# Shared expert fused with the second normalisation, ten of its tiles inside attention

**Profiler page.** How to read it: one execution, slowest core, us unless ns; L and a number is a source line. 1 busy time by engine, 2 the same in 40 slices (tenths; PEclk the granted TensorE clock), 3 DMA queues, 4 the chain that set the end, 5 groups by cost and what they waited for, 6 DMA issues and landing times.

```text
span 862.5 us, 14623 instructions; the slowest of 8 cores (839.8 to 862.5 us)
## 1 busy us (share of the span) xinstructions
PE 644.0 (75%) x4067; PEld 288.3 (33%) x4067; DVE 384.3 (45%) x590; ACT 322.5 (37%) x424; POOL 341.7 (40%) x404
## 2 busy tenths in 40 slices
PE   0332577498588889988788597909888898999884
PEld 0332232222222222222244253404344354444441
DVE  5144456268224556776187842202333233333332
ACT  0403253366366545675424132202222232332321
POOL 2000516208300123344104572203777666565654
PEclk9999867679778655676599799958999999999998
DMA  9996199858950377989958999973999988687786
GB/s 216 255 336 193 22 176 254 118 147 185 265 70 3 76 198 188 228 183 215 239 178 190 194 219 235 208 175 76 149 145 152 134 131 121 112 134 113 112 122 84
DMA packets 72617, 141.25 MB, mean 164 GB/s; under 512 B 9408, under 2 KB 36512, under 8 KB 72544
## 3 DMA queue, kind: packets, MB, share of 16 engines
q0 software_dynamic: 47040, 62.43, 51.9%
q1 hardware_dynamic: 24192, 77.61, 28.2%
q10 hardware_dynamic: 1312, 0.28, 0.2%
HBM read 130.57 MB, written 41.42 MB: 199 GB/s over the span
## 4 chain that ended last, share of the span: by engine, by line
DMA 33%; PE 32%; issue 12%; DVE 12%; ACT 6%; POOL 3%; ACTq 1%; DVEq 0%; POOLq 0%; SPq 0%
DMA y<-yb,idx_s 15%; DMA xg<-h_rows,idx_g 8%; PE sp L930 5%; PE ps L951 5%; DMA wq_in<-wq 4%; PE ps L887 4%; PE sp L1032 3%; DVE acc L1175 2%; DMA q_aug<-bbf 2%; DMA xg<-h_rows 2%; PE ps L964 2%; ACT pT L1607 2%; PE ps L1035 2%; POOL y L758 2%; PE sp L1035 2%
## 5 line engine op out<-in xcount | busy, mean ns | idle before, releaser
L1607 ACT ACTIVATE pT<-sp 128x1024 bf16<-128x1024 f32 (+3 forms) x160 | 140.7, 896 | 119.6 <-PE sp L934 58.6
L758 POOL DMA_INDIRECT y<-yb,idx_s x78 | 123.2, 1579 | 84.8 <-DVE yb L1463 52.6
L1035 PE MATMUL sp<-w,xT 128*128 x624 | 150.1, 384 | 2.6 <-ACT xT L1634 1.5
L1445 DVE TENSOR_TENSOR act_s<-sp,silu_s 128x512 bf16<-128x512 f32 x55 | 38.0, 691 | 171.0 <-PE sp L1035 136.5
L1634 ACT COPY xT<-ps 128x1024 bf16<-128x1024 bf16 x55 | 55.7, 1012 | 131.1 <-PE ps L1025 131.1
L930 PE MATMUL sp<-q_aug,k_aug 33*128 33x512 bf16 (+3 forms) x320 | 73.5, 454 | 34.3 <-DMA q_aug<-bbf 26.4
L1648 ACT ACTIVATE silu_s<-sp 128x512 bf16<-128x512 f32 x55 | 32.8, 597 | 153.8 <-PE sp L1035 103.9
L1463 DVE SCALAR_TENSOR_TENSOR yb<-ps,w_slot,gbv 128x512 f32<-128x512 f32 x78 | 58.6, 751 | 58.5 <-PE ps L1035 38.6
L1035 PEld LDWEIGHTS sp<-w,xT 128*128 128x128 bf16 x624 | 59.9, 99 | 70.8 <-issue 17.4
L1035 PE MATMUL ps<-w,actT 128*128 x312 | 77.5, 393 | 1.1 <-ACT actT L1640 1.1
L951 PE MATMUL ps<-pT,va 128*32 128x512 bf16 (+3 forms) x320 | 73.5, 457 | 0.0
(11 more groups left out here) (204 smaller groups left out, 896.3 us busy)
## 6 DMA issues: line engine op xcount, KB each, us to landing
wm<-wmod SPq DMA_DIRECT2D x48, 512.0 KB, 10.1
xr<-x SPq DMA_DIRECT2D x16, 512.0 KB, 16.7
w<-w_up POOLq DMA_DIRECT2D x64, 128.0 KB, 9.4
w<-w_down POOLq DMA_DIRECT2D x64, 128.0 KB, 11.3
xw<-x SPq DMA_DIRECT2D x16, 512.0 KB, 7.1
y<-xw SPq DMA_DIRECT2D x16, 512.0 KB, 7.2
w<-w_gate POOLq DMA_DIRECT2D x64, 128.0 KB, 5.8
yb<-y SPq DMA_DIRECT2D x10, 512.0 KB, 7.1
```

The lines of the kernel that those rows point to most:

```text
L758: gpsimd.indirect_dma_start(dy_half[:, :], bass.IndirectOffsetOnAxis(ap=idx_s[:, dch, r:r + 1], axis=0), yb[:, t % 2, cols], None, compute ...
L1035: m = pe.matmul(dst, lhsT, w_k[k][:].rearrange("p a b -> p (a b)")[:, bass.ds(place, 512)], start=start, stop=stop)
L1607: act.activation(pT[:, u % 4, :, 0:w], sp[u % 2][:, :, 0:w], ACT.Exp).then_inc(a_exp, 1)
```

**Old kernel.**

| what | value |
|---|---|
| median of three timed runs | 857.5 us (856.27 to 866.83) |
| the profiled execution | 864.06 us; its slowest core's span 862.5 us, the eight cores 839.8 to 862.5 us |
| TensorE matmul busy | 644.0 us, 75% of the span |
| VectorE, ScalarE, GpSimd busy | 384.3, 322.5, 341.7 us |
| HBM traffic | 130.57 MB read, 41.42 MB written |
| the chain that ended last | DMA 33%, TensorE 32%, issue 12%, VectorE 12% |
| matmuls of the scores (L930) | 144 from 300 to 417 us, none from 417 to 560 us |
| longest DMA piece of that chain behind attention | first gather of the routed stage, 26.66 us from 552.55 us |

**Task.**

```python
mod = (silu(c) @ wmod).reshape(8, 6, 1, 1024)
sa, ca, ga, sb, cb, gb = (mod[:, k] for k in range(6))
ga = (2 * (ga >= 0) - 1) * maximum(abs(ga), 0.25)        # gb likewise
h = layernorm(x) * (1 + ca) + sa
x = x + ga * attention(h)         # 2048 tokens, 8 heads, 2 kv heads of 128 from a latent of 32, causal
h = layernorm(x) * (1 + cb) + sb
shared = (silu(h @ W_sg) * (h @ W_su)) @ W_sd            # 1024 -> 512 -> 1024
combine = the two largest of softmax(h @ W_g) over 8 experts, the rest 0
routed = sum_e combine_e * ((silu(h @ W_gate_e) * (h @ W_up_e)) @ W_down_e)
x = x + gb * (shared + routed)
```

**Patch.** The x1 and h2 of a tile stay in SBUF: `xw` and `xTr` get six buffers each, and the shared expert takes its transposed h2 from `xTr` and adds its output to `xw`, which is stored to y once. The loads of h2 and x1 and the separate store of x1 go. Ten shared tiles are placed inside the last chunk of attention, two between the last posts, and four around the routing tables. Silu is built from tanh on ScalarE and two operations of VectorE. The shared expert's weights are loaded in the chunk before; expert weights and routing tables get other places. The scores' matmuls take 64 rows in place of 33 of the same tiles.

```diff
-NX = 4
+NX = 6
...
+def shared(t):
+
+    return [[("sg", t)], [("su", t)], [("sa", t)], [("sd", t, 0), ("sd", t, 1)]]
+
+
+def steps(posts, shares):
 
     s = []
-    for step in range(2 * len(tiles) + 5):
-        for n, i in enumerate(tiles):
-            k = step - 2 * n
-            if 0 <= k < 5:
-                s += post(i)[k]
+    for step in range(2 * NT + 12):
+        for i in posts:
+            if 0 <= step - 2 * i < 5:
+                s += post(i)[step - 2 * i]
+        for t in shares:
+            if 0 <= step - 2 * t - 4 < 4:
+                s += shared(t)[step - 2 * t - 4]
     return s
...
+HELD = 10
...
     f = with_weights(f, loads((12, 13, 14, 15), LOW) + loads((20, 21), LOW))
-    f += [("ldx", 0), ("ldx", 1)] + with_weights(post_run(range(0, 3)), loads((22, 23), LOW) + loads((6, 14), UPP))
-    s += merge(attention(2), f)
-
-    f = with_weights(post_run(range(3, 12)), loads(range(8), LOW) + loads((0,), UPP))
     w = [("lws", 0), ("lws", 1)]
     for n in range(8):
         w += [("wsd", n)] + ([("lws", n + 2)] if n < 6 else [])
-    f = weave(f, w) + loads((12, 13), UPP)
+    f += [("ldx", 0), ("ldx", 1)] + with_weights(weave(steps(range(0, 3), ()), w), loads(range(8), (E,)) + loads((22, 23), LOW))
+    s += merge(attention(2), f)
+
+    f = with_weights(steps(range(3, 12), range(0, HELD)), loads(range(8), LOW[1:])) + loads((12, 13), UPP)
     s += merge(attention(3), f)
     s += [("pv", NU - 2), ("pv", NU - 1), ("nz", 3, 3), ("tail", 0)]
 
 
-    s += [("lh", 0), ("lh", 1), ("lh", 2), ("ly", 0), ("ly", 1), ("ly", 2)]
-    rest = {n: [] for n in range(-1, NT)}
-    for n, i in enumerate(range(12, 16)):
-        for k in range(5):
-            rest[n - 1 + (k + 1) // 2 if k else n - 1] += post(i)[k]
-    s += rest[-1]
-    s.append(("xt", 0))
-    early = loads((20, 21, 22, 4, 5), UPP)
-    late = loads((7, 9, 10, 11, 18, 19, 8, 23, 1, 2, 3), UPP)
-    for t in range(NT):
-        s += shared_tile(t)
-        s += rest[t]
-        if t == 4:
-            s += [("s_a", 0), ("s_b", 0)] + early
-        if t == 5:
-            s += [("s_c", 0), ("s_d", 0)]
-        if t == 7:
-            s.append(("s_e", 0))
-        if t == 8:
-            s.append(("s_f", 0))
-        if t >= 8:
-            s += late[:7]
-            del late[:7]
-    s += [("gat", NT), ("gat", NT + 1), ("xt", NT)]
+    s += with_weights(steps(range(12, 16), (HELD, HELD + 1)), loads((1, 2, 3), UPP))
+    s += [("s_a", 0), ("s_b", 0)] + loads((22, 11, 5), UPP)
+    rest = [sum(shared(t), []) for t in range(HELD + 2, NT)]
+    s += rest[0] + [("s_c", 0), ("s_d", 0)] + loads((0, 6, 14), UPP)
+    s += rest[1] + rest[2] + loads((18, 4, 19), UPP) + rest[3] + [("s_e", 0), ("s_f", 0)]
+    s += loads((20, 17, 21, 7, 9, 10), UPP) + [("gat", 0), ("gat", 1), ("xt", 0)] + loads((8, 23), UPP)
     last = [("w", 7, k) for k in range(24)]
...
-                def store_x1(i):
-                    sync.wait_ge(v_x1, 2 * (i + 1))
-                    sync.dma_start(out=dy[128 * i:128 * (i + 1), :], in_=xw[i % NX][:]).then_inc(d_x1[i % NX], 16)
...
-                def load_h2(t):
-                    k = SLOT[t]
-                    if EARLIER[t]:
-                        sync.wait_ge(p_xt, EARLIER[t][-1] + 1)
-                    elif k < 2:
-                        sync.wait_ge(p_pv, NU)
-                    else:
-                        sync.wait_ge(p_s, NU)
-                    sync.wait_ge(d_h2w[t % 2], 16 * (t // 2 + 1))
-                    sync.dma_start(out=h_rows[k], in_=d_h2[128 * t:128 * (t + 1), :]).then_inc(d_hg[k], 16)
-
-                def load_y(t):
-                    k = SLOT[t]
-                    if EARLIER[t]:
-                        sync.wait_ge(d_y[k], 16 * len(EARLIER[t]))
-                    elif k < 2:
-                        sync.wait_ge(p_tr, 16)
-                    else:
-                        sync.wait_ge(p_pv, NU)
-                    sync.wait_ge(d_x1[t % NX], 16 * (t // NX + 1))
-                    sync.dma_start(out=y_rows[k], in_=dy[128 * t:128 * (t + 1), :]).then_inc(d_yl[k], 16)
-
                 def store_y(t):
-                    k = SLOT[t]
-                    sync.wait_ge(v_y, 2 * (t + 1))
-                    sync.dma_start(out=dy[128 * t:128 * (t + 1), :], in_=y_rows[k]).then_inc(d_y[k], 16)
+                    sync.wait_ge(v_sd, 2 * (t + 1))
+                    sync.dma_start(out=dy[128 * t:128 * (t + 1), :], in_=xw[t % NX][:]).then_inc(d_y[t % NX], 16)
...
-                        rows = slice(64 * hh, 64 * hh + 33)
+                        rows = slice(64 * hh, 64 * hh + 64)
...
+                def shared_gate(t):
+                    if t == 0:
+                        pe.wait_ge(d_ws, 256)
+                    pe.wait_ge(v_xr, t + 1)
+                    b = XB[("sg", t)]
+                    claim(b)
+                    for dc in range(NDC):
+                        m = pe.matmul(ps[b], xTr[t % NX][:, dc, :], w_k[dc][:, phys(E), :], start=(dc == 0), stop=(dc == NDC - 1))
+                    m.then_inc(p_sg, 1)
+                    freed[b] = (v_sg, t + 1)
+
+                def shared_up(t):
+                    b = XB[("su", t)]
+                    claim(b)
+                    for dc in range(NDC):
+                        m = pe.matmul(ps[b], xTr[t % NX][:, dc, :], w_k[8 + dc][:, phys(E), :],
+                                      start=(dc == 0), stop=(dc == NDC - 1))
+                    m.then_inc(p_su, 1)
+                    freed[b] = (v_su, t + 1)
+
+                def shared_transpose(t):
+                    pe.wait_ge(v_su, t + 1)
+                    b = XB[("sa", t)]
+                    claim(b)
+                    for hc in range(4):
+                        m = pe.transpose(psb[b][:, 128 * hc:128 * (hc + 1)], act_h[t % 2][:, 128 * hc:128 * (hc + 1)],
+                                         identb[:])
+                    m.then_inc(p_sa, 1)
+                    freed[b] = (a_sT, t + 1)
+
+                def shared_down(t, dch):
+                    if dch == 0:
+                        pe.wait_ge(a_sT, t + 1)
+                    if t == 0:
+                        pe.wait_ge(g_wsd, 8)
+                    b = XB[("sd", t, dch)]
+                    claim(b)
+                    for hc in range(4):
+                        m = pe.matmul(ps[b], actT_h[t % 2][:, hc, :], w_k[16 + 2 * hc + dch][:, phys(E), :],
+                                      start=(hc == 0), stop=(hc == 3))
+                    m.then_inc(p_sd, 1)
+                    freed[b] = (v_sd, 2 * t + dch + 1)
...
+                def shared_silu(t):
+
+                    k = t % 2
+                    vec.wait_ge(a_th, t + 1)
+                    vec.scalar_tensor_tensor(th[k][:], th[k][:], 1.0, ps[XB[("sg", t)]], ALU.add,
+                                             ALU.mult).then_inc(v_sg, 1)
+
+                def shared_gated(t):
+                    k = t % 2
+                    vec.wait_ge(v_sg, t + 1)
+                    vec.wait_ge(p_su, t + 1)
+                    if t >= 2:
+                        vec.wait_ge(p_sa, t - 1)
+                    vec.scalar_tensor_tensor(act_h[k][:], th[k][:], 0.5, ps[XB[("su", t)]], ALU.mult,
+                                             ALU.mult).then_inc(v_su, 1)
+
+                def shared_add(t, dch):
+                    cols = slice(512 * dch, 512 * (dch + 1))
+                    vec.wait_ge(p_sd, 2 * t + dch + 1)
+                    vec.tensor_tensor(xw[t % NX][:, cols], xw[t % NX][:, cols], ps[XB[("sd", t, dch)]],
+                                      ALU.add).then_inc(v_sd, 1)
...
+                def shared_tanh(t):
+                    act.wait_ge(p_sg, t + 1)
+                    if t >= 2:
+                        act.wait_ge(v_su, t - 1)
+                    act.activation(th[t % 2][:], ps[XB[("sg", t)]], ACT.Tanh, scale=0.5).then_inc(a_th, 1)
+
+                def shared_copy(t):
+                    act.wait_ge(p_sa, t + 1)
+                    if t >= 2:
+                        act.wait_ge(p_sd, 2 * (t - 1))
+                    act.copy(actT_h[t % 2][:].rearrange("p a b -> p (a b)"), psb[XB[("sa", t)]][:, 0:512]).then_inc(a_sT, 1)
```

More of the change, by code:

```diff
@@ L152, in merge, with routed_tile @@
     return s
[L156 to L162, removed]
+USES = [sum(t % NX == k for t in range(NT)) for k in range(NX)]
+def routed_tile(t):
+    s = []
+    if t + 2 < NR:
+        s.append(("gat", t + 2))
+    s.append(("g", t))
     if t:
@@ L165, in shared_tile @@
     s.append(("u2", t))
-    if t + 1 < NT:
+    if t + 1 < NR:
         s.append(("xt", t + 1))
@@ L212, in schedule @@
     f = weave(prep_turn(1) + prep_project(1), sums[2] + rows[2] + fold)
-    f = with_weights(weave(f, prep_rows(2)), [("lwo", h) for h in range(8)] + loads((15, 16, 17), UPP) + loads((16, 17), LOW))
+    f = with_weights(weave(f, prep_rows(2)), [("lwo", h) for h in range(8)] + loads((15, 16), UPP) + loads((16, 17), LOW))
     s += merge(attention(0), f)
```

(184 more changed lines are left out.)

25 lines of the change are left out of this document (removed).

**Predicted.** It took attention's end as bound by TensorE and the shared expert by TensorE and DMA together: 857 + 35 - 10 - 50 gives 832, rounded down to 828 us for less DMA inside attention; range 790 to 855.

**After the run.** The kernel now needs 3.4% more time.

The kernel after takes 889.09 us (884.8 to 911.67), the kernel before beside it 859.38 us: a ratio of 1.0342, with a 95% interval of 1.0267 to 1.0416. The kernel before was timed anew with every group of runs (859.38, 864.25 and 868.13 us), so runs are compared by their ratio to it, and 1% stands for 8.6 us. Some executions run longer at a lower granted clock: medians take all of them, ratios leave them out, and the one trace of the kernel after over 33 rows (third experiment) is of such an execution.

The account below looks back on a forecast made before the run.

Parts of the forecast that it names:

- Ten tiles add 70 us to attention's last chunk: Attention's end: ten shared tiles, some 7 us of TensorE each, add 70 us, over 100 at clock 0.62.
- The old work of that chunk shrinks from 105 to 75 us: Attention's end: 64-row scores and full matmuls bring the clock near 0.97, shrinking old work from about 105 us to 75.
- The forecast's sum: Attention's end moves 35 us later, from 70 us of new tiles and old work shrinking from about 105 to 75.
- The chunks before give back 10 us: Attention's earlier chunks give back 10 us.
- The tail falls from 163 to 113 us, by its traffic: Shared stage, 417 to 580 us, DMA full: less traffic gives about 113 us in place of 163, 50 less.
- 88 and 16 forecast: Shared stage's remaining DMA: 80 weight parts, 88 us, and some 5 MB of other traffic, 16 us.
- The routed stage stays: Routed experts: the stage stays at 278 us.
- The strongest way to no gain: Clock stays near 0.6, ten tiles cost over 100 us in attention, 890 us; slower by over 2% got 0.07.

Follow-up runs that it names:

- third experiment: The kernel after with scores over 33 rows in place of 64, nothing else changed: 904.87 us, ratio 1.0375 to the kernel before.

**Why the prediction was wrong.**

**The main cause.** The ten shared tiles cost 75 us where the change puts them, in the last chunk of attention, and had cost 28 us where they came from, behind attention. Leaving them out of the kernel after took it from 1.0342 to 0.947 of the kernel before; leaving ten out of the kernel before took that to 0.9675. The 64 rows of the scores, put into the kernel before alone, gave 21 us (0.9761). 75 - 28 - 21 is 26 us, beside a measured loss of 29. The three are not independent: with the ten tiles inside attention, going back to 33 rows moved the ratio only from 1.0342 to 1.0375, within the intervals.

**Why they are dear in attention.** The last chunk was TensorE's already: busy 84.8 of 94.0 us. With ten tiles it takes 153.1 us, with the ten left out of the same kernel 83.7. Of the difference of 69.4 us, 56.2 are TensorE busy for longer and 13.2 are more waits in its fixed order; with the ten in, 29.6 of the 30.8 us that it waits there end on VectorE, which is busy for only 81.1 us of the 153.1. With seven of eight gate and up matmuls gone, and every wait kept, TensorE was busy 27.1 us less and the chunk 24.3 us shorter; what was still left of the ten, against none of them, is 29.1 us of TensorE's time and 16.1 us of waits. About 13.5 of the 75 us, and not on top of the 69.4, come from ScalarE's loads of function tables, 1,283 ns each, 6 for Tanh and 5 for the logarithms that follow: with Exp for Tanh they vanish, the last chunk is 11.3 us shorter, and the kernel goes from 1.0342 to 1.0185 (intervals that overlap). The Trainium skill, "ScalarE: Activation LUTs", section "Table sets: the hidden batching unit", has exp with tanh in one set and exp with ln in another, so that passing between tanh and ln changes the set; the trace agrees, with loads at L1650 (Tanh) and L1617 (Ln). How the waits that remain divide between the steps of a tile was not measured.

**Why they were cheap behind attention.** The tail is held by four second normalisations, then by the routing tables, then by the expert weights that wait for the tables and the last stores, and by the first gather behind them. The shared tiles ran largely inside that time: leaving ten out of the kernel before took 65.3 us of TensorE's work out of the tail and shortened it by 27.1. With ten gone, the tail is 137.6 us in the old kernel and 137.7 in the new one, from 164.7. That they agree to a tenth is chance, as their chains differ: in the old kernel GpSimd's tables, its issue of weight loads and a gather of 21.7 us come last, in the new one the last three shared tiles stand behind the tables, and the last store, the weight loads that wait for it and a gather of 7.7 us behind them. In the new one TensorE waits 32.3 us in one piece for the first gather, which GpSimd issues only at 596.09 us, and 15.4 us in one piece for VectorE, which has the routing maps ahead of a shared tile. Pieces of the new chain:

```profile
569.38 8.95 DMA y<-xw
...
596.09 7.73 DMA xg<-h_rows,idx_g
```

TensorE's waits in the tail after, from 511 to 606 us (total, times, longest):

```profile
PE ps L1007 <- DMA xg<-h_rows,idx_g: 32.3, 1, 32.3
PE ps L957 <- DVE act_h L1437: 19.6, 3, 15.4
```

**Point by point.**

- *Ten tiles add 70 us to attention's last chunk, all of it TensorE's own time.* The number is right, 69.4 us by the traces with and without them, in part by luck: 56.2 are TensorE's time and 13.2 are waits, for which its sum had no term.
- *The old work of that chunk shrinks from 105 to 75 us as the clock nears 0.97.* This step failed. It counted every us that TensorE's own work gets shorter as a us of the chunk. The clock came, 0.92, but the old work went from 94.0 us to 83.7 alone (the ten left out, clock 0.89), 10 us. At the higher clock TensorE was busy 18.7 us less and idle 8.4 us more (9.2 to 17.6 us): it waited 10.4 us for VectorE and 6.2 for ScalarE in place of 6.7 and 1.8, and their own work stayed what it was, 58.3 and 60.0 us of 61.0 and 61.1. Either part of the change brings the clock here, the 64 rows without the ten tiles (0.89) or the ten tiles over 33 rows (0.89 to 0.95). The forecast's sum has a slip besides: 70 less 30 is 40 us, and it says 35.
- *The chunks before give back 10 us.* About right: the last chunk starts 7.6 us sooner.
- *The tail falls from 163 to 113 us, by its traffic.* This step failed too. It took the tail to be bound by the sum of what DMA moves. Its terms were near: the two queues took 79.5 and 12.7 us of 16 engines' time, for 88 and 16 forecast, and DMA's share in the tail fell from 92.9% to about 67%. But the tail stayed at 137.7 us: the loads are held by order, with queues all but empty for 30 us and full only from 551 us. 23 us of the 50 forecast were not there.
- *The routed stage stays.* Right, 280.5 and 276.7 us.
- *The strongest way to no gain was a clock near 0.6, at 890 us.* The time was that, the mechanism was not: the clock rose.

The forecast was for a chunk end 25 us later (35 less 10) and a tail 50 us shorter. It was 51.5 us later (59.1 less 7.6) and the tail 27 us shorter. Either miss alone would have left about nothing of the gain; both together made a loss.

**What to carry to other kernels.**

Before moving work off a stretch, leave it out there once and see what the time gives: the ten tiles' TensorE time was not far apart in the two places (65 and 56 us), but 28 us could be had from one and 75 had to be paid in the other. Move work to where the engine that it needs is idle, and in a stage in which every engine waits in turn look at its order before emptying it (no run here changed that order alone). When a clock rises, only the part that no other engine limits gets shorter, so a gain from it is bounded by the waits that come forward.

**What was not expected of the hardware.**

- Scores over 64 rows in place of 33 of the same tiles raise the granted clock with nothing else changed: 0.71 to 0.87 from the 7th to the 12th logarithm and 0.63 to 0.79 in attention's last chunk, that is more time at 2.4 GHz and less at 1.2, while TensorE is busy for less of both stretches. Put into the kernel before alone this is worth 21 us (ratio 0.9761).
- The two ways to a higher clock do not add up. With ten tiles of full-array matmuls in it, the last chunk was at 0.89 to 0.95 over 33 rows and at 0.92 to 0.95 over 64 on the eight cores, and the rows were then worth nothing that the times could tell (1.0375 and 1.0342).
